# The element-wise products un, eun and the weighted expert outputs move from VectorE to GpSimd, in new orders of work

**Profile.** The page is one execution under the profiler, slowest core; times in us unless marked ns, Lnnn a source line. Parts: engine busy times, 40 slices in busy tenths (PEclk is TensorE's granted clock), DMA queues, the critical chain, the costliest instruction groups (busy, mean ns, idle before and its releaser), DMA issues.

```text
span 237.9 us, 2781 instructions; the slowest of 8 cores (233.5 to 237.9 us)
## 1 busy us (share of the span) xinstructions
PE 183.8 (77%) x782; PEld 87.8 (37%) x782; DVE 199.1 (84%) x275; ACT 170.1 (72%) x284; POOL 120.1 (50%) x52
## 2 busy tenths in 40 slices
...
GB/s 95 258 134 0 35 100 210 206 64 77 175 216 133 153 105 32 14 213 212 105 236 228 32 74 202 116 2 137 205 45 3 107 24 1 4 89 75 0 3 32
DMA packets 18953, 24.69 MB, mean 104 GB/s; under 512 B 2446, under 2 KB 18298, under 8 KB 18938
## 3 DMA queue, kind: packets, MB, share of 16 engines
...
q10 hardware_dynamic: 144, 0.03, 0.1%
...
## 4 chain that ended last, share of the span: by engine, by line
DVE 31%; PE 31%; issue 24%; ACT 6%; DMA 5%; SPq 1%; DVEq 0%
PE ps_job L536 19%; DVE states L1029 18%; DVE ps_b L1015 9%; PE ps_b L536 6%; PE ps_du L536 6%; DMA drep<-delta_scratch 3%; ACT dec L850 3%; DMA w_average<-in_average 2%; ACT L723 2%; DVE yz L1040 1%; DVE x_or_prod L941 1%; DVE un L910 1%; SPq L477 1%; ACT xs L729 0%; DVE ps_b L983 0%
## 5 line engine op out<-in xcount | busy, mean ns | idle before, releaser
L1097 POOL TENSOR_TENSOR states<-states,bcrep 128x1500 f32<-128x1500 f32 (+1 forms) x32 | 106.1, 3321 | 77.3 <-DMA bcrep<-bc_scratch 40.5
L1029 DVE TENSOR_TENSOR_SCAN states<-dec,ps_b 128x750 f32<-128x750 f32 x64 | 106.6, 1696 | 1.1 <-PE ps_job L536 1.1
L850 ACT ACTIVATE dec<-drep,decay 128x374 f32<-128x374 f32 x112 | 57.3, 594 | 8.7 <-DVE states L1029 6.4
L1015 DVE TENSOR_TENSOR ps_b<-ps_du,bcrep 128x750 f32<-128x750 f32 x64 | 57.1, 931 | 3.5 <-DMA bcrep<-bc_scratch 3.0
L723 ACT ACT_TABLE_LOAD x39 | 50.0, 1283 | 1.4 <-PEq L1116 0.7
L536 PE MATMUL ps_du<-du,w_sel_d 128*128 128x375 f32 x64 | 33.8, 628 | 8.8 <-DVE ps_b L1015 8.8
L536 PE MATMUL ps_job<-eun,w_w 128*128 128x375 f32 x52 | 23.4, 562 | 4.6 <-issue 4.0
L536 PEld LDWEIGHTS ps_du<-du,w_sel_d 128*128 128x128 f32 x64 | 14.0, 236 | 24.3 <-issue 20.7
L729 ACT ACTIVATE hidden<-ps_job,w_cols 128x375 f32<-128x375 f32 x26 | 14.4, 572 | 11.5 <-PE ps_job L536 11.3
L536 PE MATMUL ps_job<-states,w_sum_n 128*32 128x375 f32 x256 | 21.9, 481 | 0.2 <-POOL states L1097 0.2
L536 PE MATMUL ps_job<-un,w_conv_rep 128*128 128x375 f32 x32 | 13.0, 540 | 5.3 <-issue 2.7
...
## 6 DMA issues: line engine op xcount, KB each, us to landing
...
```

Source lines behind the costliest of these rows:

```text
L850: ins = act.activation(dec[:, step % DEC_SLOTS, k * T + 1:k * T + T], drep[:, n % 2, g, seg(r)], ACT.Exp, scale=decay[:, 1, at:at + 1])
L1015: v.tensor_tensor(ps_b[:, part].rearrange("p (a b) -> p a b", b=T), ps_du[:, step % 2, 0:T].unsqueeze(1).to_broadcast([P, NG // 2, T]), bc ...
L1029: v.tensor_tensor_scan(states[:, step % ST_SLOTS].rearrange(flat)[:, part][:, order], dec[:, step % DEC_SLOTS, r + i * half:r + i * half + ...
L1097: g.tensor_tensor(states[:, step % ST_SLOTS, part], states[:, step % ST_SLOTS, part], bcrep[:, n % 2, 1, part], ALU.mult)\
```

**Timings so far.**

| | before |
|---|---|
| median of 3 runs (lowest to highest) | 240.45 us (239.29 to 242.18) |
| the profiled execution's own time / its span | 239.68 us / 237.9 us |
| spans of the 8 cores | 233.5 to 237.9 us |
| VectorE (DVE) busy | 199.1 us, 84% |
| TensorE (PE) busy | 183.8 us, 77% |
| ScalarE (ACT) busy | 170.1 us, 72% |
| GpSimd (POOL) busy | 120.1 us, 50% |
| chain of waits, by engine | DVE 31%, PE 31%, issue 24%, ACT 6%, DMA 5% |

**Computes.**

```python
h = tok(x)                           # convolution, norm over the clip, PReLU: 375 tokens x 64 channels a clip
h = h + 0.5 * (mamba_f(layernorm(h)) + reversed(mamba_b(reversed(layernorm(h)))))
h = h + ffn(layernorm(h))

def mamba(u):                        # d = 128 channels, 16 states
    x, z = split(u @ in_w.T)
    x = silu(causal_conv4(x) + conv_b)
    delta = softplus(dt(x) @ dt_w.T + dt_b); B, C = projections of x
    h[t] = exp(delta[t] * A) * h[t-1] + delta[t] * x[t] * B[t]
    return ((h * C).sum(states) + x * D) * silu(z) @ out_w.T

def ffn(u):                          # 8 experts, each token's two best weigh, the others have weight 0
    return sum(weight[e] * (gelu(u @ 66.00:110.00 44.00, 34.17 (x145) 16.37 (x144) 43.94 (x40) 40.05 (x68) 29.83 (x11) 0.89 0.64 128[e] + b1[e]) @ 170.00:198.00 28.00, 24.05 (x101) 10.17 (x102) 27.27 (x43) 12.95 (x22) 18.62 (x9) 0.90 0.28 57[e] + b2[e]) for e in range(8))
```

**Change tried.** GpSimd takes `un` of clips 1 to 3, `eun` of clips 0 to 2 and `prod` of clips 0 and 1. It reads no PSUM here: ScalarE leaves the reciprocal deviation in `sq` instead of in the bank, and moves the experts' outputs of clips 0 and 1 into `prod` with their bias. `eun` by GpSimd is made on all 128 rows, and a bias `no_h` of -256 in the exponential makes the rows of the unused half zero. The tables of all engines and the order of the transfers are new. The diff, cut to its core:

```diff
+NO_H = -256.0
+UN_BY_POOL, EUN_BY_POOL, PROD_BY_POOL = (1, 2, 3), (0, 1, 2), (0, 1)
...
 BEFORE = {
-    'pool': [],
+    'pool': [('un', 1), ('skip', 0)],
...
 BESIDE = {
     'pe': {
...
-        4: [('dt', 2), ('x', 3), ('z', 2), ('cen', 3), ('bc', 1), ('cen', 2), ('z', 0), ('dt', 3), ('var', 2)],
-        25: [('sum', 5), ('exp', 0, 2), ('exp', 0, 0), ('exp', 0, 3)],
-        26: [('exp', 0, 1), ('hid', 1, 4), ('hid', 1, 3), ('hid', 1, 7), ('hid', 1, 1), ('hid', 1, 5)],
-        29: [('base', 0), ('hid', 1, 2), ('sum', 6)],
-        30: [('hid', 1, 6), ('hid', 1, 0), ('evar', 2)],
...
+        3: [('x', 3), ('x', 2)],
+        4: [('dt', 2), ('bc', 1), ('dt', 3), ('cen', 3), ('cen', 2), ('z', 0)],
+        5: [('z', 2), ('var', 2), ('sum', 0)],
+        23: [('hid', 0, 7), ('hid', 0, 6), ('trans', 0), ('exp', 0, 2), ('hid', 1, 5)],
+        24: [('logit', 1), ('exp', 0, 0)],
+        25: [('sum', 5), ('exp', 0, 1)],
+        26: [('exp', 0, 3), ('hid', 1, 4), ('hid', 1, 3), ('hid', 1, 2), ('hid', 1, 1)],
+        29: [('base', 0), ('trans', 1), ('evar', 2), ('hid', 1, 6), ('sum', 6)],
+        30: [('exp', 1, 1), ('exp', 1, 0), ('exp', 1, 3), ('logit', 2), ('hid', 2, 3), ('hid', 2, 6), ('hid', 2, 1),
+            ('exp', 1, 2), ('hid', 2, 0)],
...
     'act': {
-        3: [('dt', 2), ('x', 3), ('z', 2), ('cen', 3), ('bc', 1), ('cen', 2), ('z', 0), ('dt', 3), ('var', 2),
-            ('var', 3)],
-        28: [('exps', 1), ('hid', 1, 4), ('hid', 1, 7), ('hid', 1, 3), ('hid', 1, 1), ('trans', 1), ('out', 2),
-            ('hid', 1, 5)],
-        29: [('result', 0), ('hid', 1, 2), ('hid', 1, 0)],
-        30: [('hid', 1, 6), ('evar', 2), ('hid', 2, 1), ('hid', 2, 6), ('hid', 2, 3), ('hid', 2, 2), ('exps', 2),
-            ('hid', 2, 4), ('trans', 2), ('hid', 2, 5), ('hid', 2, 0)],
...
+        3: [('x', 3), ('x', 2), ('dt', 2), ('bc', 1), ('dt', 3), ('cen', 3), ('z', 0), ('z', 2), ('cen', 2),
+            ('var', 2)],
+        21: [('evar', 1), ('hid', 0, 7), ('hid', 0, 6), ('hid', 1, 5), ('trans', 0), ('exp', 0, 2)],
+        23: [('exp', 0, 0)],
+        26: [('exp', 0, 1), ('hid', 1, 4), ('hid', 1, 3), ('exp', 0, 3), ('exps', 1)],
+        28: [('hid', 1, 2), ('hid', 1, 1), ('out', 2)],
+        29: [('hid', 1, 7), ('hid', 1, 0), ('result', 0)],
+        30: [('trans', 1), ('evar', 2), ('hid', 1, 6), ('exp', 1, 0), ('exp', 1, 1), ('exp', 1, 3), ('hid', 2, 3),
+            ('hid', 2, 6), ('hid', 2, 1), ('exps', 2)],
+        31: [('exp', 1, 2), ('hid', 2, 0), ('trans', 2), ('hid', 2, 2), ('hid', 2, 7), ('hid', 2, 5), ('hid', 2, 4),
...
     'pool': {
-        0: [('skip', 0), ('skip', 1)],
-        3: [('du', 2)],
-        9: [('du', 3), ('du', 4)],
-        10: [('du', 5)],
-        19: [('du', 6)],
-        23: [('du', 7)],
-        25: [('gather', 0, 0)],
-        26: [('gather', 0, 1), ('gather', 0, 2)],
-        31: [('gather', 1, 0), ('gather', 1, 1), ('gather', 1, 2)],
+        0: [('skip', 1)],
+        5: [('du', 2), ('du', 3), ('un', 2), ('un', 3)],
+        11: [('eun', 0)],
+        12: [('du', 4)],
+        13: [('du', 5)],
+        14: [('du', 6)],
+        16: [('du', 7)],
+        21: [('eun', 1)],
+        25: [('prod', 0, 1), ('prod', 0, 3), ('prod', 0, 0), ('prod', 0, 2), ('gather', 0, 0), ('gather', 0, 1),
+            ('gather', 0, 2)],
+        28: [('eun', 2)],
+        31: [('prod', 1, 2), ('prod', 1, 0), ('prod', 1, 1), ('prod', 1, 3), ('gather', 1, 0), ('gather', 1, 1),
+            ('gather', 1, 2)],
     'dve': {
-        (1, 2): [('un', 1)],
-        (6, 3): [('un', 2), ('gate', 0), ('un', 3)],
-        (26, 2): [('prod', 0, 2), ('gate', 5), ('gating', 1, 1), ('prod', 0, 0), ('gating', 1, 2)],
-        (26, 3): [('gating', 1, 3), ('prod', 0, 3), ('gating', 1, 4), ('gating', 1, 5)],
-        (27, 0): [('prod', 0, 1), ('gating', 1, 6)],
-        (30, 3): [('eun', 2), ('prod', 1, 1), ('prod', 1, 0)],
-        (31, 0): [('prod', 1, 3)],
...
-DMAS = [('load', 'w1'), ('write delta', 1), ('write bc', 1), ('write bc', 0), ('read delta', 1), ('read bc', 0),
-    ('read bc', 1), ('load', 'w2'), ('write delta', 2), ('write bc', 2), ('read delta', 2), ('write delta', 3),
-    ('read bc', 2), ('write bc', 3), ('read delta', 3), ('read bc', 3), ('write delta', 4), ('write bc', 4),
-    ('read delta', 4), ('read bc', 4), ('write bc', 7), ('write delta', 5), ('write bc', 5), ('read delta', 5),
-    ('write bc', 6), ('write delta', 6), ('read bc', 5), ('write delta', 7), ('read delta', 6), ('read bc', 6),
+DMAS = [('write delta', 1), ('write bc', 1), ('write bc', 0), ('read delta', 1), ('read bc', 0), ('read bc', 1),
+    ('write delta', 2), ('write delta', 3), ('write bc', 2), ('read delta', 2), ('read bc', 2), ('write bc', 3),
+    ('read delta', 3), ('read bc', 3), ('load', 'w1'), ('write delta', 4), ('write bc', 4), ('read delta', 4),
+    ('read bc', 4), ('write bc', 5), ('write bc', 7), ('write bc', 6), ('write delta', 5), ('read delta', 5),
+    ('write delta', 6), ('read bc', 5), ('load', 'w2'), ('write delta', 7), ('read delta', 6), ('read bc', 6),
     ('read delta', 7), ('write w', 0), ('read w', 0), ('read bc', 7), ('write w', 1), ('read w', 1), ('write w', 2),
     ('read w', 2)]
...
+    for n in range(2):
+        put("no_h", [0.0 if p // CH != n % 2 else NO_H for p in range(P)], n)
...
+        def wait_un(eng, c):
+            if c in UN_BY_POOL:
+                eng.wait_ge(un_by_pool[c], 1)
+            else:
+                wait_taken(eng, ("var", c))
+
+        def wait_eun(eng, n):
+            if n in EUN_BY_POOL:
+                eng.wait_ge(eun_made, EUN_BY_POOL.index(n) + 1)
+            else:
+                wait_taken(eng, ("evar", n))
+
+        def wait_prod(eng, n, pair):
+            if n in PROD_BY_POOL:
+                eng.wait_ge(prod_by_pool, EPAIRS * PROD_BY_POOL.index(n) + EPAIRS)
+            else:
+                wait_taken(eng, ("exp", n, pair))
 
...
-                        wait_taken(sp, ("exp", n - 1, p))
+                        wait_prod(sp, n - 1, p)
...
-                    act.activation(variance, sq[:, n % 2], ACT.Exp, scale=-0.5).then_inc(rstd_ready, 1)
+                    if n in UN_BY_POOL:
+                        act.activation(sq[:, n % 2], sq[:, n % 2], ACT.Exp, scale=-0.5).then_inc(taken(entry), 1)
+                    else:
+                        act.activation(variance, sq[:, n % 2], ACT.Exp, scale=-0.5).then_inc(rstd_ready, 1)
...
-                    act.activation(variance, sq[:, 0, 0:T], ACT.Exp, scale=-0.5).then_inc(erstd_ready, 1)
+                    if n in EUN_BY_POOL:
+                        act.activation(sq[:, 0, 0:T], sq[:, 0, 0:T], ACT.Exp, scale=-0.5, bias=col("no_h", n % 2))\
+                           .then_inc(taken(entry), 1)
+                    else:
+                        act.activation(variance, sq[:, 0, 0:T], ACT.Exp, scale=-0.5).then_inc(erstd_ready, 1)
...
+                elif kind == "exp":
+                    if n:
+                        wait_job(act, ("base", n - 1))
+                    take(entry, prod[:, entry[2]], ACT.Identity, bias=col("b2", entry[2]))
...
-                    v.wait_ge(rstd_ready, n + 1)
+                    v.wait_ge(rstd_ready, n + 1 - len([c for c in UN_BY_POOL if c < n]))
...
+                elif kind == "un":
+                    wait_taken(g, ("var", n))
+                    g.wait_ge(pads_zeroed, 1)
+                    g.tensor_tensor(un[:, n, PAD - SHIFT:PAD + T], cen[:, n % 2], sq[:, n % 2], ALU.mult).then_inc(un_by_pool[n], 1)
+                elif kind == "eun":
+                    wait_taken(g, ("evar", n))
+                    g.wait_ge(eun_zeroed, 1)
+                    if n > 1:
+                        wait_jobs(g, ("logit", n - 2), *[("hid", n - 2, e) for e in range(EXPERTS)])
+                    g.tensor_tensor(eun[:, n % 2], cen[:, n % 2, 0:T], sq[:, 0, 0:T], ALU.mult).then_inc(eun_made, 1)
+                elif kind == "prod":
+                    pair = entry[2]
+                    wait_taken(g, ("exp", n, pair))
+                    g.wait_ge(w_in[n], 16 * PAIR)
+                    g.tensor_tensor(prod[:, pair], prod[:, pair], spread_w[:, pair], ALU.mult).then_inc(prod_by_pool, 1)
```

More of the change, by code:

```diff
@@ L53 @@
 for _name, _n in (("tok_w", TAPS), ("tok_b", 1), ("gamma", 1), ("beta", 1), ("alpha", 1), ("conv_b", 2), ("dt_b", 2),
-                  ("D", 2), ("a_log", 2 * DG * NG), ("b1", EXPERTS), ("b2", EPAIRS), ("eps_clip", 1), ("eps_ln", 1)):
+                  ("D", 2), ("a_log", 2 * DG * NG), ("b1", EXPERTS), ("b2", EPAIRS), ("eps_clip", 1), ("eps_ln", 1), ("no_h", 2)):
     COLS[_name] = (sum(n for _, n in COLS.values()), _n)
@@ L67 @@
 BEFORE = {
[L68 to L74, removed]
-    'pool': [],
-    'dve': [('conv', 0), ('mean', 0), ('conv_w', 0), ('prelu', 0), ('conv', 1), ('conv_w', 1), ('mean', 1), ('un', 0),
-        ('brep', 0), ('prelu', 1), ('brep', 1), ('du', 0), ('brep', 3), ('du', 1), ('brep', 2)],
```

(125 more changed lines are left out.)

23 lines of the change are left out of this document (13 added, 10 removed).

**Outcome.** The kernel now needs 3.2% less time.

The changed kernel takes 233.02 us (median of 4 runs, 232.66 to 237.90) against 241.31 us for the kernel before beside it. The ratio is 0.968 with a 95% interval of 0.958 to 0.977, some 8 us faster.

A forecast was written before the change was run, and what follows sets the result against it. VectorE was taken to bound the kernel from 66 to 198 us. 6.5 us of moved work plus 1.5 us for w1 less 2 us given back made 6 us, from 240.45 to 234.4 us, range 229.5 to 240.5.

The forecast's parts named there:

- VectorE bounds the kernel while the scans run, and 6.5 us of its work leave: From 66 to 198 us: un, eun and seven prod leave VectorE, 7.4 us, some 6.5 us counting after overlap.
- GpSimd has room for 13.7 us of multiplies: Fourteen operations of about 980 ns each, 13.7 us, were claimed to fit into GpSimd's idle time.
- 1.5 us from the later load of w1: Transfers: w1's 512 KB go behind the first bcrep reads; 1.5 us of VectorE's 3.04 us bcrep wait estimated as gain.
- 2 us given back by GpSimd's queue: Products ahead of the first gather and weightings of steps 26 and 27, and ahead of clip 1's tail gather, cost 2 us.
- the 242 us of the other side: GpSimd's queue blocks on ScalarE's evictions, scans wait for states: about 3 us at each of three; slower by over 1%: 0.07.

**Why the prediction was right, and which of its terms were not.**

The forecast was 234.4 us (229.5 to 240.5) and faster; the kernel takes 233.02 us, 0.968 of the time before.

- *VectorE bounds the kernel while the scans run, and 6.5 us of its work leave.* Right, and this is the main cause of the gain: over the cores its work in that stretch fell by 6.8 us (for the 6.5 forecast) and the stretch from 172.5 to 166.3 us. With only the weighted outputs put back on VectorE the kernel took 238.24 us, 1.8 us of it because TensorE's last sum then ran in part or wholly at half the clock, and with only un and eun put back in their old form 239.44 us.
- *GpSimd has room for 13.7 us of multiplies.* Right: they took 976 to 984 ns each, and its work in the stretch went from 116 to 125 us of 165. By the Trainium skill, "GPSIMD Engine Reference", Elementwise — side-by-side cycle accounting, a two-operand fp32 add of 2048 elements takes 1.96 times as long there as on VectorE; the trace agrees in kind, with 980 against 529 to 536 ns at 375 elements, 1.8 times.
- *1.5 us from the later load of w1.* Missed: it was mis-sized. The wait of 3.04 us for bcrep was that of one core, the slowest; the seven others waited 0.0 to 0.8 us, 0.8 us being the mean of all eight. With w1 alone loaded first again, and the rest of the new order kept, the time was 233.55 us, which can't be told from 233.02. No core of the changed kernel waits for bcrep, so the order as a whole may be worth those 0.8 us on average and more on the slowest core; it wasn't tried alone.
- *2 us given back by GpSimd's queue.* Missed: of the right order in size, but not from that cause. VectorE's idle time in the stretch went from a mean of 1.8 us (seven cores before, without the one that waited for bcrep) to 2.9 us (2.0 to 4.1), so 1.1 us. It stands ahead of gates (`yz`, a unit's sum times silu(z)), for TensorE, and of one softmax sum, for ScalarE. The gates' part goes with TensorE's clock: the same sum took 2.74 us on core 3, with no wait at the gate behind, and 4.42 us on core 4 at a granted clock of 0.61, with a wait of 1.46 us. No wait of VectorE in the stretch is for GpSimd, and the stretch behind the last scan didn't grow (34.3 against 34.5 us).
- *What the prediction left out.* It gave the new orders no value. With the fourteen multiplies moved and the old orders kept, VectorE's work fell just as far (163.90 us), and the kernel took 243.84 us, 1.018 of before. That is near the 242 us of the other side that the prediction had named, but not by its mechanism: it had scans wait for a free slot of `states`, and five of the eight cores have no such wait, the others 0.2 to 1.6 us. What VectorE waited for was mostly TensorE, ScalarE and bcrep. The one wait that was followed: GpSimd picked up eun 0 only after a weighting of 3.37 us, a job on it stood in TensorE's queue ahead of the next drive's operand, and the drive came 2.06 us late. The new orders without the moves didn't gain in the form that was tried: with all multiplies back on VectorE, both operands in SBUF, the kernel took 250.4 us, of which about 8 us are the collision told in the last section. Added up, the two partial returns give an estimate of 233.0 + 5.2 + 6.4 = 244.6 us. So the gain came with both, and the sum came out near because the prediction took the moved work for hidden, which it was only with the new orders and transfers.
- *Where luck came in.* The sum credited 1.5 us to w1 that can't be found and debited some 1 us more than VectorE's idle time rose. The two errors partly cancel.
- *A second part of the gain was not in the sum.* The old form also holds a PSUM bank until VectorE gets to it. With un and eun back in that form the kernel lost 6.4 us. The stretch of the scans grew by 6.8 us over the cores, of which 3.1 us are work and the rest waits of VectorE. One of them, of 1.54 us, begins where TensorE stood 3.32 us for such a bank; a gate's wait grew by 0.4 us behind another. The rest is in part ScalarE's and wasn't traced to banks.

Left open: the new orders with all fourteen multiplies in their old form were not tried, so what the orders are worth by themselves isn't measured, and orders and transfers were never taken apart but for w1. Which entries of the new tables keep the moved work hidden isn't known either.
